# Input layer norms of two transformer blocks as per-tile stages, and one rotary table scaled later

## The chip, the cores and the metric

The kernel runs on the 8 cores of one Trainium2 chip, as one program with no traffic between the cores. Its time is the device time of the slowest core in microseconds (us).

## The reference, cut to what matters

```
x = x + linear_attention(layernorm(x))
x = x + ffn(layernorm(x))        # two transformer layers
x = x + time_mixing(layernorm(x))
x = x + ffn(layernorm(x))        # the same two layers again

layernorm(x): (x - mean) / sqrt(var + 1e-5)        # over 128 channels
layer:  h = shift_token(x); q, k, v = split(h @ wqkv)
        q, k = l2norm(q) * q_scale, l2norm(k) * k_scale
        q, k = rotary(q, k)                        # cos/sin tables by position
        x = x + local_attention(q, k, v) @ wo
        ... gated feed-forward with its own layer norm
```

x is 4 batches of 1024 tokens of 128 channels, all in fp32. Two cores share a batch; each computes tokens in tiles of 128 tokens (token on the partition, channel along the row).

## The kernel before

`hybrid_block` runs a chain of blocks. A block (`nc.Block()`) holds one instruction stream for each engine; all engines meet at its end before the next block starts. The order is: `linear_attention`; the first `transformer` (8 tiles, called the first pass below); time mixing (its own `layernorm` and three blocks); the second `transformer` (5 tiles, the second pass); the store. Each `transformer` is two blocks: `layernorm`, and then `transformer_layers`.

`layernorm` works in two groups of tiles. VectorE (DVE) takes `bn_stats` and `bn_aggr` for the group (L2224, L2228), GpSimd (POOL) adds the epsilon (L2246) and raises to the power -1/2 (L2249), and VectorE normalises each tile into `mem.ua` (`tensor_scalar`, L2234). Behind its two groups GpSimd writes zeros into one window of `kT`, into `v0` (128 x 2048) and into one column of `hT` (L2252). TensorE (PE) starts only in the next block.

`transformer_layers` is a software pipeline over 16 items (8 tiles in each of two layers) or 10 items (5 tiles). Each engine has a list of stages with a lag; a table `STEPS` gives every item a first step (0, 22, 48, 69, 94, 123, 171, 201, ... for 8 tiles; 0, 22, 49, 100, 124, ... for 5). A stage of an item stands at first step + lag, and an engine's stream is all its stages in the order of these steps; at equal steps the order of the list decides. The steps give an order alone, and no time. Every engine takes its stream strictly in order and waits on semaphores.

Stages of one item that matter here, by engine:

- PE: `transpose_u` (tile of `ua` into bank 0, L752), `queries_keys` (4 matmul records, L651, into banks 1 and 2), `transpose_k`, `transpose_q` (L697), `sims` (L742).
- DVE: `hT` (bank 0 to `hT`, L322 and L328), `rotate` (L385 to L387, reads banks 1 and 2 and `rope`), `sum_squares` (L367), `kT` (L393), `mask_and_max_0` and `_1` (L337, L342), `invert_sums` (L354), `update` (L400). A pair of tiles has `normalise` (L428), a `tensor_scalar` of the same shape as L2234.
- ACT: `squares` (L513, frees banks 1 and 2 together with `rotate`), `norms` (L535, L537), `qT` (L527), `exps` (L553).
- POOL: `clamp` (L266), `rotated_sum` (L271, 128 x 1024), `scale_qk` (L277, 128 x 1024), `scale_probs` (L254, 128 x 512).

`linear_attention` ends with a chain that leads to a mixing matrix: `linear` (L886) and `minus_absolute` (L893, both inputs in SBUF) on DVE for two halves of the tokens, exponential and logarithm on ACT (L1003, L1006), `softplus` (L899), products on PE (L1053), the mixing matrix and its transpose (`a_mixT_ready`, L950), and then `gated` (L908), output products and `residual` (L916). Beside this GpSimd multiplies the rotary tables of both layers by the scales: two products of 128 x 2048 (L978), one behind the other.

The load of the weights is issued by the sync engine in order, in one list; `f_done` and `b_done` (feed-forward and time-mixing weights) are waited for in the first and the second `layernorm` block.

Of the kernel before, what the change touches and what calls it, by code (L numbers as in the profile page):

```python
# [8 lines left out]
ALU = mybir.AluOpType  # L9
# [119 lines left out]
FF_SEMS = ("f_shifted", "f_hi_ready", "f_lo_ready", "f_stats", "f_var_ready", "f_eps_added",  # L129
# [28 lines left out]
class Stream:  # L158
# [7 lines left out]
    def __init__(self, first, base, group_base, v0_base, begin, group_step):  # L166
# [3 lines left out]
        self.v0_base = v0_base  # L170
        self.item_of = {k: g for g, k in enumerate(self.begin)}
# [11 lines left out]
    def at(self, g):  # L183

        return self.base + g + 1
# [44 lines left out]
def transformer_layers(nc, mem, f, sem, s, restart):  # L230
# [14 lines left out]
    with nc.Block() as block:  # L245

        @block.gpsimd
        def _(pool):
            pool_wait = Waits(pool, sem)

            def scale_probs(g, half):
# [43 lines left out]
            def add_bias(q):  # L295
# [7 lines left out]
                8: [  # L303
                    (items, 222, rotated_sum), (items, 235, clamp), (items, 305, scale_probs_0),
                    (items, 290, scale_probs_1), (groups, 65, add_bias), (items, 236, scale_qk),
                    (groups, 4, low), (groups, 18, rstd)],
                5: [
                    (items, 68, clamp), (groups, 25, low), (items, 78, rotated_sum), (groups, 79, add_bias),
# [5 lines left out]
        def _(dve):  # L314
            dve_wait = Waits(dve, sem)

# [138 lines left out]
            def output(q):  # L455
# [8 lines left out]
                8: [  # L464
                    (groups, 15, normalise), (groups, 0, stats), (items, 334, update),
# [4 lines left out]
                5: [  # L470
                    (items, 0, hT), (groups, 46, gate), (items, 31, sum_squares), (items, 91, mask_and_max_0),
# [6 lines left out]
        def _(sync):  # L478
            sync_wait = Waits(sync, sem)

            def shifted_values(g):
                sync_wait("v_ready", at(g))
# [104 lines left out]
        def _(pe):  # L587
# [144 lines left out]
            def sims(g):  # L732
                i = s.place(g)
                wait("qT_ready", at(g))
# [13 lines left out]
            def transpose_u(g):  # L748
                if s.layer(g):
                    wait("f_out_ready", group_at(s.group_with(g - s.count)))  # L750
                bank0_free()
# [88 lines left out]
def linear_attention(nc, mem, a, sem, xp_loaded, a_loaded, x_loaded, rope_loaded):  # L840
# [10 lines left out]
    with nc.Block() as block:  # L851
# [105 lines left out]
        def _(pool):  # L957
# [19 lines left out]
            for layer in range(DEPTH):  # L977
                nc.gpsimd.tensor_tensor(mem.rope[:, layer], a.rope_raw[:, :, :, :],  # L978
                                        a.qk_scales[:, layer].unsqueeze(1).to_broadcast([P, T, 4, D]),
                                        ALU.mult).then_inc(sem["a_ropes"], 1)  # L980

# [1224 lines left out]
def layernorm(nc, mem, sem, parts, base, addend=None, loaded=None, memsets=()):  # L2206
# [5 lines left out]
    with nc.Block() as block:  # L2212

        @block.vector
        def _(dve):
            def stats(g):
                first, last_tile = parts[g]
                tiles = slice(first, last_tile)
                if addend is not None:
                    nc.vector.tensor_tensor(mem.x[:, tiles], mem.x[:, tiles], addend[:, tiles, :],  # L2220
                                            ALU.add).then_inc(sem["l_summed"], 1)
                    dve.wait_ge(sem["l_summed"], at(g) - NG)
# [46 lines left out]
def hybrid_block(nc, arr, out):  # L2269
# [3 lines left out]
    with ExitStack() as ctx:  # L2273
# [13 lines left out]
        with ExitStack() as phase:  # L2287
# [21 lines left out]
            with semaphores(nc, A_SEMS) as sem_a:  # L2309
                nc.gpsimd.memset(mem.minus_half[:, :], -0.5).then_inc(sem_a["a_consts"], 1)  # L2310
                linear_attention(nc, mem, a, sem_a, xp_done, a_done, x_done, rope_done)

        def transformer(times, parts, ln_base, bases, addend, loaded):
            s = Stream(parts[0][0], *bases, *STEPS[T - parts[0][0]])
# [169 lines left out]
```

## Time and profile before

| | |
|---|---|
| median of 3 runs | 614.56 us (614.19 to 615.37) |
| the profiled execution's own time | 621.77 us |
| its span (core 5, the slowest) | 620.0 us |
| spans of all cores | 609.3 to 620.0 us |
| busy on core 5: PE, DVE, ACT, POOL | 463.7, 407.5, 298.0, 287.7 us |
| `linear_attention` on core 5 | up to 52.7 us |
| first `layernorm` block | from 53.7 to 60.4 us |
| first `transformer_layers` | from 60.7 to 271.4 us |
| last `layernorm` block | from 461.8 to 467.3 us |
| last `transformer_layers` | from 467.6 to 616.3 us |

All positions are in us from the first instruction of core 5, unless a core is named. A busy share says nothing of what bounds the kernel, since the blocks have different limits. In a line of the timeline the first number is the start, the second the duration, and what stands in brackets is how long the engine was idle before and what ended that. A record of an instruction that was held back by another engine can be longer than its work.

### The profile page before, as it was taken

What the parts mean: (1) busy time and instruction counts of PE and PEld (TensorE: products, weight loads), DVE (VectorE), ACT (ScalarE), POOL (GpSimd) and SP (SyncE); (2) the same over time, 40 slices, a digit from 0 to 9 for tenths busy, and PEclk for the clock granted to TensorE, in tenths of its full rate; (3) what the DMA queues carried; (4) which work ended last, traced back from release to release, by engine and by line L of the source; (5) the groups of instructions that cost most, each with busy time, mean ns of one, the idle gap of its engine ahead of it and who ended that gap; (6) DMA issues with size and microseconds to landing.
All of it is one profiled execution on the core that took longest, in us unless ns stands there. A gap on an engine that the chain in (4) does not pass through costs nothing. (4 is left out here: it accounts for less than half of the span.)

```text
span 620.0 us, 15968 instructions; the slowest of 8 cores (609.3 to 620.0 us)
## 1 busy us (share of the span) xinstructions
PE 463.7 (75%) x6394; PEld 338.1 (55%) x6394; DVE 407.5 (66%) x1045; ACT 298.0 (48%) x908; POOL 287.7 (46%) x381
## 2 busy tenths in 40 slices
PE   2643588999778999837993389898735598866986
PEld 1443246777446777733552267676521356743775
DVE  3545579886798886654545878774364786468754
ACT  0420159887348987112245346553200487435971
POOL 2702358773466684124232974510142665237831
PEclk9967589999988999976797578989755899999999
DMA  7910001110001110000000000000000011000110
GB/s 224 281 49 1 0 22 34 42 27 11 0 20 34 36 35 11 1 1 1 0 2 1 3 4 5 4 5 4 2 2 0 0 41 34 6 1 19 36 26 23
DMA packets 11114, 16.22 MB, mean 26 GB/s; under 512 B 2336, under 2 KB 6304, under 8 KB 10912
## 3 DMA queue, kind: packets, MB, share of 16 engines
q1 hardware_dynamic: 11040, 15.20, 9.4%
q8 instruction: 51, 0.84, 0.6%
q14 instruction: 23, 0.19, 0.1%
HBM read 8.57 MB, written 0.33 MB: 14 GB/s over the span
## 5 line engine op out<-in xcount | busy, mean ns | idle before, releaser
L553 ACT ACTIVATE probs<-logits,neg_max 128x128 f32<-128x128 f32 x208 | 80.9, 393 | 7.4 <-DVE neg_max L342 7.3
L651 PE MATMUL bank<-wqkv,hT 128*128 128x512 f32 x104 | 63.1, 738 | 24.2 <-DVE rot_s L387 19.1
L271 POOL TENSOR_TENSOR rot_c<-rot_c,rot_s 128x1024 f32<-128x1024 f32 x26 | 61.3, 2359 | 21.0 <-DVE rot_s L387 21.0
L254 POOL TENSOR_TENSOR probs<-probs,sums 128x512 f32<-128x512 f32 x52 | 54.0, 1040 | 32.6 <-DVE sums L354 32.6
L277 POOL TENSOR_TENSOR rot_c<-rot_c,rnorm 128x1024 f32<-128x1024 f32 x26 | 49.5, 1903 | 26.9 <-ACT rnorm L537 25.9
L513 ACT ACTIVATE sq<-bank 128x1024 f32<-128x1024 f32 x26 | 26.5, 1020 | 73.0 <-PE bank L651 72.9
L651 PEld LDWEIGHTS bank<-wqkv,hT 128*128 128x128 f32 x104 | 21.3, 227 | 48.9 <-issue 43.6
L337 DVE TENSOR_TENSOR logits<-bank,mask 128x512 f32<-128x512 f32 x52 | 35.4, 681 | 9.6 <-PE bank L742 9.4
L758 PE MATMUL bank<-hnT,w 128*128 128x256 f32 (+1 forms) x168 | 38.7, 372 | 2.4 <-DVE rot_s L387 1.8
L553 ACT ACTIVATION_READ_ACCUMULATOR probs<-logits,neg_max 128x1 f32 x208 | 39.6, 191 | 0.0
L742 PE MATMUL bank<-kT,qT 64*64 64x128 f32 x832 | 30.5, 287 | 11.1 <-ACT qT L527 8.0
L342 DVE TENSOR_REDUCE neg_max<-logits 128x4 f32<-128x512 f32 x52 | 35.7, 686 | 1.8
L634 PE MATMUL bank<-ident,probs 128*128 128x128 f32 x208 | 31.8, 282 | 6.5 <-DVE kT L393 4.2
L385 DVE TENSOR_TENSOR rot_c<-bank,rope 128x1024 f32<-128x1024 f32 x26 | 31.7, 1219 | 2.5 <-ACT sq L513 2.2
L742 PEld LDWEIGHTS bank<-kT,qT 64*64 64x64 f32 x832 | 24.0, 139 | 16.9 <-ACT qT L527 9.9
L688 PE MATMUL bank<-pT,v 128*64 128x64 f32 x832 | 31.0, 226 | 1.9 <-ACT pT L499 1.3
L688 PEld LDWEIGHTS bank<-pT,v 128*64 128x64 f32 x832 | 27.6, 137 | 8.2 <-issue 7.1
L499 ACT COPY pT<-bank 128x512 f32<-128x512 f32 x52 | 29.0, 579 | 6.0 <-PE bank L634 5.8
L758 PEld LDWEIGHTS bank<-hnT,w 128*128 128x128 f32 x168 | 27.3, 181 | 7.8 <-issue 2.6
L367 DVE TENSOR_REDUCE ss<-sq 128x16 f32<-128x1024 f32 x26 | 31.3, 1205 | 0.0
L634 PEld LDWEIGHTS bank<-ident,probs 128*128 128x128 f32 x208 | 23.4, 143 | 14.0 <-DVE kT L393 6.9
L697 PEld LDWEIGHTS bank<-ident,rot_c 128*128 128x128 f32 x208 | 24.8, 147 | 11.2 <-issue 8.3
(287 smaller groups left out, 1184.1 us busy)
## 6 DMA issues: line engine op xcount, KB each, us to landing
v<-v SPq DMA_DIRECT2D x48, 128.0 KB, 2.3
wqkv<-in_wqkv_dram SPq DMA_DIRECT2D x1, 1536.0 KB, 14.3
rope_raw<-in_rope_dram SPq DMA_DIRECT2D x1, 1024.0 KB, 9.0
w<-in_w_dram SPq DMA_DIRECT2D x1, 682.0 KB, 15.2
a_x<-in_x_own_dram SPq DMA_DIRECT2D x2, 256.0 KB, 4.3
x_res<-in_x_ring_dram SPq DMA_DIRECT2D x1, 512.0 KB, 10.4
wo<-in_wo_dram SPq DMA_DIRECT2D x1, 512.0 KB, 16.8
a_weights<-in_a_w_dram SPq DMA_DIRECT2D x1, 448.0 KB, 5.0
```

Of the source, the lines that this page charges most:

```text
L254: nc.gpsimd.tensor_tensor(f.probs[:, g % 4, heads], f.probs[:, g % 4, heads], f.sums[:, g % 4, 1, heads].unsqueeze(2).to_broadcast([P, H / ...
L271: nc.gpsimd.tensor_tensor(f.rot_c[:, g % 2], f.rot_c[:, g % 2], f.rot_s[:, g % 2], ALU.add).then_inc(sem["rot_summed"], 1)
L277: nc.gpsimd.tensor_tensor(f.rot_c[:, g % 2], f.rot_c[:, g % 2], f.rnorm[:, g % 4, :].unsqueeze(2).to_broadcast([P, 16, D]), ALU.mult).then ...
L337: nc.vector.tensor_tensor(f.logits[:, r, heads], mem.bank67[:, half * 512:(half + 1) * 512].rearrange("p (h k) -> p h k", h=H // 2), mem.m ...
L342: nc.vector.tensor_reduce(f.neg_max[:, g % 4, heads], f.logits[:, r, heads], AX.X, ALU.max, negate=True).then_inc(sem[f"max_ready_{half}"], 1)
L385: nc.vector.tensor_tensor(out_c, qk, table(0, 0), ALU.mult)
L553: last = nc.scalar.activation(f.probs[:, g % 4, h, :], f.logits[:, g % 2, h, :], ACT.Exp, bias=f.neg_max[:, g % 4, h:h + 1], accum_out=f.s ...
L634: last = nc.tensor.transpose(mem.bank45[:, h * P:(h + 1) * P], f.probs[:, g % 4, h, :], mem.ident[:, :])
L651: last = nc.tensor.matmul(mem.bank12[:, a * 512:(a + 1) * 512], f.hT[:, c0:c0 + P], mem.wqkv[:, s.layer(g), a * 512:(a + 1) * 512], start= ...
L688: last = nc.tensor.matmul(mem.bank3[e * D:(e + 1) * D, c * P + w * W:c * P + (w + 1) * W], v[:, g % 4, cols], f.pT[:, g % 2, 4 * e + c, w ...
L742: last = nc.tensor.matmul(mem.bank67[w * W:(w + 1) * W, e * 512 + c * P:e * 512 + (c + 1) * P], f.qT[rows, g % 2, c, w * W:(w + 1) * W], f ...
L758: last = nc.tensor.matmul(bank[0:m, c * 256:c * 256 + width * P], mem.w1[:, layer, half * HID + c0:half * HID + c0 + m], f.hnT[:, q % 2, 0 ...
```

## The change

The `layernorm` block ahead of each `transformer_layers` is gone. Its work is now in the pipeline, for the items of layer 0: on DVE `input_stats` (`bn_stats`, `bn_aggr` of one tile) and `normalise_input` (`tensor_scalar`), on POOL `input_rstd` (two instructions on one column), and `transpose_u` waits for `n_ready`. The two large memsets are a POOL stage `clear` of the first item, between `input_rstd` of item 0 and of item 1, and the small one is DVE's first instruction; `sims` and the copies of `v0` wait for `n_cleared`. The second layer's rotary product on POOL waits for `a_mixT_ready`. Both waits for weights move to a sync stream of `linear_attention`.

```diff
+            def input_rstd(g):
+                if s.layer(g) == 0:
+                    t, n = s.tile(g), s.before + g + 1
+                    pool_wait("n_var", n)
+                    nc.gpsimd.tensor_scalar(mem.rstd[:, t:t + 1], mem.moments[:, t, 1:2], LN_EPS, None,
+                                            ALU.add).then_inc(sem["n_eps"], 1)
+                    pool_wait("n_eps", n)
+                    nc.gpsimd.tensor_tensor(mem.rstd[:, t:t + 1], mem.rstd[:, t:t + 1], mem.minus_half[:, 0:1],
+                                            ALU.pow).then_inc(sem["n_rstd"], 1)
+
+            def clear(g):
+                if g == 0:
+                    nc.gpsimd.memset(f.kT[:, :, T, :], 0.0)
+                    nc.gpsimd.memset(f.v0[:, :, :], 0.0).then_inc(sem["n_cleared"], 1)
...
                 8: [
+                    (items, 128, input_rstd), (items, 138, clear),
                     (items, 222, rotated_sum), (items, 235, clamp), (items, 305, scale_probs_0),
...
                 5: [
+                    (items, -43, input_rstd), (items, -33, clear),
                     (items, 68, clamp), (groups, 25, low), (items, 78, rotated_sum), (groups, 79, add_bias),
...
+            nc.vector.memset(f.hT[:, s.first * P:s.first * P + 1], 0.0)
+
+            def input_stats(g):
+                if s.layer(g) == 0:
+                    t = s.tile(g)
+                    nc.vector.bn_stats(mem.stats[:, t, :], mem.x[:, t, :]).then_inc(sem["n_stats"], 1)
+                    dve_wait("n_stats", s.before + g + 1)
+                    nc.vector.bn_aggr(mem.moments[:, t, :], mem.stats[:, t, :]).then_inc(sem["n_var"], 1)
+
+            def normalise_input(g):
+                if s.layer(g) == 0:
+                    t = s.tile(g)
+                    dve_wait("n_rstd", s.before + g + 1)
+                    nc.vector.tensor_scalar(mem.ua[:, t, :], mem.x[:, t, :], mem.moments[:, t, 0:1], mem.rstd[:, t:t + 1],
+                                            ALU.subtract, ALU.mult).then_inc(sem["n_ready"], 1)
...
                 8: [
+                    (items, 113, input_stats), (items, 143, normalise_input),
...
                 5: [
+                    (items, -58, input_stats), (items, -28, normalise_input),
...
             def shifted_values(g):
+                sync_wait("n_cleared", 1 if s.before == 0 else 2)
...
             def sims(g):
                 i = s.place(g)
+                wait("n_cleared", 1 if s.before == 0 else 2)
...
                     wait("f_out_ready", group_at(s.group_with(g - s.count)))
+                else:
+                    wait("n_ready", s.before + g + 1)
...
             for layer in range(DEPTH):
+                if layer:
+                    pool.wait_ge(sem["a_mixT_ready"], 1)
                 nc.gpsimd.tensor_tensor(mem.rope[:, layer], a.rope_raw[:, :, :, :],
...
+        @block.sync
+        def _(sync):
+            for semaphore, count in later:
+                sync.wait_ge(semaphore, count)
...
             with ExitStack() as phase:
                 f = FfnMemory(nc, phase, times)
-                layernorm(nc, mem, sem, parts, ln_base, addend, loaded, [
-                    (f.kT[:, :, T, :], 0.0), (f.v0[:, :, :], 0.0), (f.hT[:, s.first * P:s.first * P + 1], 0.0)])
                 transformer_layers(nc, mem, f, sem, s, times == 0)
```

## Rows read from the trace of the kernel before

**Rows 1.** Head of the profile's page.
```profile
span 620.0 us, 15968 instructions; the slowest of 8 cores (609.3 to 620.0 us)
```
**Rows 2.** Timeline of linear attention, core 5: start, duration, engine, line, operation.
```profile
23.87 1.23 DVE L886 TENSOR_TENSOR a_lin<-bank,a_bias_row 128x1024 f32<-128x1024 f32 x1 [1.09 <-PE bank L1037]
...
24.86 4.66 POOL L978 TENSOR_TENSOR rope<-rope_raw,qk_scales 128x2048 f32<-128x2048 f32 x1
25.13 5.47 DVE L893 SCALAR_TENSOR_TENSOR a_log<-a_lin 128x1024 f32<-128x1024 f32 x1
...
31.77 1.23 DVE L893 SCALAR_TENSOR_TENSOR a_log<-a_lin 128x1024 f32<-128x1024 f32 x1
```
**Rows 3.** The same first L893, timelines of core 0 and of core 7.
```profile
26.40 3.54 DVE L893 SCALAR_TENSOR_TENSOR a_log<-a_lin 128x1024 f32<-128x1024 f32 x1
...
26.00 5.67 DVE L893 SCALAR_TENSOR_TENSOR a_log<-a_lin 128x1024 f32<-128x1024 f32 x1
```
**Rows 4.** Timeline of the first layer norm block and the pipeline's start, core 5.
```profile
53.69 0.87 DVE L2224 BATCH_NORM_STATS2 x_stats<-x_res 128x6 f32<-128x128 f32 x4 [0.98 <-PEq L2266]
...
57.69 0.31 POOL L2252 MEMSET kT<- 128x256 f32 x1
...
57.77 2.66 DVE L2234 TENSOR_SCALAR u_a<-x_res,x_moments,x_rstd 128x128 f32<-128x128 f32 x4 [0.21 <-POOL x_rstd L2249]
57.94 1.80 POOL L2252 MEMSET v<- 128x2048 f32 x1
...
61.24 0.28 DVE L322 COPY hT<-bank 64x128 f32<-64x128 f32 x1 [0.81 <-PE bank L752]
```
**Rows 5.** Single lines by source: durations are shortest/median/longest in ns.
```profile
L2224 DVE BATCH_NORM_STATS2 x_stats<-x_res x21: 259/276/295, 53.7 to 462.9; 128x6 f32<-128x128 f32 x21
...
L2228 DVE BATCH_NORM_AGGREGATE x_moments<-x_stats x21: 148/149/182, 54.6 to 463.4; 128x2 f32<-128x6 f32 x21
...
L2234 DVE TENSOR_SCALAR u_a<-x_res,x_moments,x_rstd x21: 327/341/2087, 56.4 to 467.0; 128x128 f32<-128x128 f32 x21
```
**Rows 6.** Stretches of core 5: length, busy time by engine, granted clock, DMA.
```profile
60.70:66.00 5.30, 4.44 (x6) 1.59 (x6) 0.66 (x3) 0.29 (x1) 0.00 (x0) 0.50 0.00 0
...
84.00:100.00 16.00, 12.32 (x111) 7.51 (x110) 15.71 (x28) 12.59 (x45) 12.37 (x10) 1.00 0.15 34
```
**Rows 7.** VectorE's groups in the first pipeline: count, busy us, mean ns.
```profile
L428 DVE TENSOR_SCALAR hn<-h,h_moments,h_rstd 128x128 f32<-128x128 f32 x16 | 7.7, 526 | 1.1 <-POOL h_rstd L292 1.0
```
**Rows 8.** Timeline of the last layer norm block, and one single-column power.
```profile
461.83 0.49 DVE L2224 BATCH_NORM_STATS2 x_stats<-x_res 128x6 f32<-128x128 f32 x2 [0.84 <-PEq L2266]
...
462.69 0.23 POOL L2246 TENSOR_SCALAR x_rstd<-x_moments 128x2 f32<-128x2 f32 x1 [8.84 <-DVE x_moments L2228]
...
468.13 0.28 DVE L322 COPY hT<-bank 64x128 f32<-64x128 f32 x1 [0.80 <-PE bank L752]
...
539.51 0.55 POOL L292 TENSOR_TENSOR h_rstd<-h_rstd,minus_half 128x1 f32<-128x1 f32 x1 [3.06 <-DVE h_rstd L419]
```
**Rows 9.** Timeline of the second pass's fill, items 0 to 2, core 5.
```profile
481.60 1.90 POOL L277 TENSOR_TENSOR rot_c<-rot_c,rnorm 128x1024 f32<-128x1024 f32 x1 [1.74 <-ACT rnorm L537]
...
483.41 1.21 DVE L367 TENSOR_REDUCE ss<-sq 128x16 f32<-128x1024 f32 x1
...
484.70 0.24 POOL L266 TENSOR_SCALAR ss<-ss 128x16 f32<-128x16 f32 x1 [1.20 <-DVE ss L367]
...
484.98 0.21 ACT L535 ACTIVATE rnorm<-ss 128x16 f32<-128x16 f32 x1 [3.46 <-POOL ss L266]
...
487.08 1.03 ACT L513 ACTIVATE sq<-bank 128x1024 f32<-128x1024 f32 x1 [1.65 <-PE bank L651]
...
488.36 1.22 DVE L385 TENSOR_TENSOR rot_c<-bank,rope 128x1024 f32<-128x1024 f32 x1
...
492.19 2.35 POOL L271 TENSOR_TENSOR rot_c<-rot_c,rot_s 128x1024 f32<-128x1024 f32 x1
...
493.13 0.68 DVE L393 COPY kT<-bank 128x512 f32<-128x512 f32 x1
```

More of the change, by code:

```diff
@@ L128 @@
             "oT_ready", "wo_done", "u_updated")
-FF_SEMS = ("f_shifted", "f_hi_ready", "f_lo_ready", "f_stats", "f_var_ready", "f_eps_added",
+FF_SEMS = ("n_stats", "n_var", "n_eps", "n_rstd", "n_ready", "n_cleared", "f_shifted", "f_hi_ready", "f_lo_ready", "f_stats", "f_var_ready", "f_eps_added",
            "f_rstd_ready", "f_normed", "f_hnT_done", "f_hnT_ready", "f_gate_done", "f_up_done", "f_gelu_ready",
@@ L170, in __init__ @@
         self.v0_base = v0_base
+        self.before = 0 if first == 0 else T
         self.item_of = {k: g for g, k in enumerate(self.begin)}
@@ L837, with linear_attention @@
           "a_bias_added", "a_ropes", "a_q_scaled", "a_consts")
-def linear_attention(nc, mem, a, sem, xp_loaded, a_loaded, x_loaded, rope_loaded):
+def linear_attention(nc, mem, a, sem, xp_loaded, a_loaded, x_loaded, rope_loaded, later):
     def banks(i):
@@ L2221, in stats @@
                                             ALU.add).then_inc(sem["l_summed"], 1)
-                    dve.wait_ge(sem["l_summed"], at(g) - NG)
+                    dve.wait_ge(sem["l_summed"], at(g))
                 for t in range(first, last_tile):
@@ L2310, in hybrid_block, with transformer @@
                 nc.gpsimd.memset(mem.minus_half[:, :], -0.5).then_inc(sem_a["a_consts"], 1)
-                linear_attention(nc, mem, a, sem_a, xp_done, a_done, x_done, rope_done)
-        def transformer(times, parts, ln_base, bases, addend, loaded):
-            s = Stream(parts[0][0], *bases, *STEPS[T - parts[0][0]])
+                linear_attention(nc, mem, a, sem_a, xp_done, a_done, x_done, rope_done, (f_done, b_done))
+        def transformer(times, first, bases):
+            s = Stream(first, *bases, *STEPS[T - first])
             with ExitStack() as phase:
                 f = FfnMemory(nc, phase, times)
-                layernorm(nc, mem, sem, parts, ln_base, addend, loaded, [
-                    (f.kT[:, :, T, :], 0.0), (f.v0[:, :, :], 0.0), (f.hT[:, s.first * P:s.first * P + 1], 0.0)])
                 transformer_layers(nc, mem, f, sem, s, times == 0)
@@ L2321, in transformer @@
             return s.at(n - 1), s.group_at(len(s.groups) - 1), [s.v0_copies(n - 4 + (slot - n) % 4) // 16 for slot in range(4)]
-        bases = transformer(0, sequence, 0, (0, 0, [0] * 4), None, f_done)
+        bases = transformer(0, 0, (0, 0, [0] * 4))
         with ExitStack() as phase:
@@ L2328, in hybrid_block @@
                 a.stage_one(nc, stage)
-                layernorm(nc, mem, sem, sequence, len(sequence), mem.ua, b_done)
+                layernorm(nc, mem, sem, sequence, 0, mem.ua)
                 with semaphores(nc, B1_SEMS) as sem_b:
@@ L2339, in hybrid_block @@
                     time_mixing_outputs(nc, mem, a, sem_b)
-        transformer(1, own, 2 * len(sequence), bases, None, None)
+        transformer(1, RESTART, bases)
         with nc.Block() as block:
```

## Prediction

> **What bounds the kernel now.** I read the page first, then timelines of the three places that the diff touches, then single lines. The span is 620.0 us on the slowest core and 609.3 on the fastest [rows 1]; the cores share nothing, so each place counts on every core, and the slowest core's own luck sets the reported time. The blocks follow one another, so a us won inside one is won at the end unless a later wait of the same block takes it back. Three things are to be seen. In linear attention DVE's first L893 takes 5.47 us where the second, of the same shape, takes 1.23 [rows 2]. In front of each pipeline PE does nothing while DVE and POOL make the layer norms: from DVE's first statistics at 53.69 to the first `hT` at 61.24 are 7.55 us [rows 4], and 6.30 in the second pass, 461.83 to 468.13 [rows 8]. And once the pipeline is full, DVE is the bound: busy 15.71 of 16 us from 84 to 100, against 12.32 for PE and 12.37 for POOL [rows 6].
>
> **The rotary product.** L893 runs with both inputs in SBUF while POOL's second product of 128 x 2048 runs from 24.86 to 29.52; it ends at 30.60, 1.08 us behind it [rows 2]. So it was held until POOL was done, and lost 5.47 - 1.23 = 4.24 us. L886, with one input in PSUM, ran in its 1.23 us although POOL's first product ended only at 24.86 [rows 2]. With the second product behind `a_mixT_ready`, L893 finds POOL idle. Everything behind it (exponential, logarithm, `softplus`, PE) is one chain, so the loss is regained in full: 4.2 us on core 5. The first L893 takes 3.54 us on core 0 and 5.67 on core 7, the smallest and the largest of the 8 cores [rows 3], so 2.3 to 4.4 us; the middle of the two is 3.3, which I take for a core at large. The moved product takes 4.66 us on POOL, beside PE's output products and L908 and L916, each with one input in PSUM like L886. I cost it at nothing: from L950 to the block's end at 52.7 are 10 us. If that cover fails, L908 waits for POOL and 3.5 us come back (a rival below). The Trainium skill (SBUF — State Buffer, Who interferes with whom) says that a DVE instruction with two SBUF inputs contends with a GpSimd instruction that reads SBUF, and one with at most one SBUF input outside the 2-port modes does not; by this rule L908 and L916 stay clear, and the trace agrees, with L893 at 5.47 us and L886 at 1.23.
>
> The waits for weights move to the sync stream of this block; the last load is issued near 30 us and the block ends past 48 even when 4.2 us shorter, so they cost nothing. If a load were late, the whole block end would wait.
>
> **The start of the first pass.** Count from DVE's first statistics, after the small memset that now stands there (between 0 and the 0.31 of the larger one [rows 4]; I take 0.1). Statistics and aggregate of one tile: 0.28 + 0.15 [rows 5] + 0.05 of handover, to 0.58. POOL: epsilon 0.23 and a one-column power 0.55 [rows 8], with 0.09 and 0.08 of handover, to 1.53. Now POOL's order is `input_rstd(0)`, `clear`, `input_rstd(1)`: the memsets, without a wait, take 57.69 to 59.74, 2.05 us [rows 4], to 3.58. In the trace the same memsets held the `tensor_scalar` behind them: four that should take 1.2 took 2.66 from 57.77 and one lasted 2.087 [rows 4, 5]; so item 0's `normalise_input` is late too. But what is queued decides: DVE's order is stats 0, 1, normalise 0, stats 2, normalise 1, `hT` 0. `hT(0)` stands behind `normalise_input(1)`, which waits for `input_rstd(1)`: 0.23 + 0.08 + 0.55, to 4.45; normalise 0.34; `hT(0)` at 4.87. Against 7.55 that wins 2.7 us, and not the whole block's 7. PE's clock there was granted at 0.50, the 1.2 GHz level, from 60.7 to 66 [rows 6], after its idle time; I leave it so.
>
> **What the first pass pays.** By the steps, the order on DVE puts item 2's normalise between `hT(1)` and `rotate(0)` (0.2 on the path), items 3 and 4's work and item 5's statistics where DVE waits for PE's slow first products (free), and normalise 5, 6, 7 and statistics 6, 7 behind `rotate(3)`, `kT(3)` and `inv13`, where DVE is full. Those cost 3 x 0.34 + 2 x 0.45 = 1.9. A `tensor_scalar` of this shape among POOL's long products has a mean of 0.526 against 0.341 undisturbed [rows 7, 5], so 0.2 each: 0.6. Sum 0.2 + 1.9 + 0.6 = 2.7. It cancels the 2.7 won. On POOL, `input_rstd(6)` and `(7)` stand ahead of `clamp(3)` and `clamp(4)` and wait for statistics behind `invert_sums_0` and `kT(3)`; `norms` on ACT comes up to 1 us later. ACT has 3.4 us idle in 16 [rows 6], so nothing for that.
>
> **The second pass.** The start is the same 4.87 against 6.30: 1.4 won. But POOL's order is ..., `input_rstd(3)`, `clamp(0)`, `rotated_sum(0)`, `input_rstd(4)`, `scale_qk(0)`, `clamp(1)`, and DVE has `input_stats(4)` only behind `sum_squares(1)`. In the old times `sum_squares(1)` ends at 484.62 [rows 9]; statistics to 485.1, `input_rstd(4)` to 486.1. `scale_qk(0)`, which ran at 481.60 [rows 9], now runs to 488.0, `clamp(1)` 0.24 to 488.25. Behind it on ACT, `norms(1)` (two records of 0.21) stands ahead of `squares(2)`, which so starts at 488.7 instead of 487.08, lasts 1.03, and `rotate(2)` starts at 489.75 instead of 488.36: 1.4 lost [rows 9]. Next, `rotated_sum(2)` moves with it, 2.35 us from 493.6 to 495.95, and `normalise_input(4)` stands ahead of `kT(1)`, which ran at 493.13 and would run at 494.5: the `tensor_scalar` is held till 495.95 and costs 0.3 more. That puts `kT(1)` at 496.2, another 1.7 later. Second pass: -1.4 + 1.4 + 1.7 = +1.7. Bounds: with neither delay reaching the path, -1.4; with both and nothing absorbed, +1.7. I take +1.4 to 1.7, as DVE is full behind it.
>
> **The sum.** Core 5: -4.2 + 0.0 + 1.7 = -2.5, from 621.77 to 619.3 for the profiled execution, which lies 7.2 above the median of the runs (its core 5 is an outlier). A core at large: -3.3 + 0.0 + 1.5 = -1.8. The runs' slowest core is some mixture; I take -2.1: 614.56 - 2.1 = 612.5.
>
> **Rivals.**
> 1. The forecast: attention gives 2.3 to 4.4, the norms give most of their gain back. 611.0 to 613.6. Chance 0.50.
> 2. The stages lie beside other work after all: the delay in the second pass is absorbed behind 512, and the norms fill DVE's gaps. Then 3.3 + 2.5 + 1.4 = 7.2 are won: 607.4; half of it 610. For it: idle time of DVE before layer 1. Against: 15.71 of 16 [rows 6]. Chance 0.12.
> 3. No change to be told: the clock of PE. The cold stretch at a pipeline's start runs at 0.50 [rows 6]; one more us of it in each pass, from the later second item, eats the 2: 613.4 to 615.7. Against: PE's pause ahead of each pass becomes shorter. Chance 0.16.
> 4. The moved rotary product collides with L908 after all: 43.6 is inside its 42.4 to 47.0, so 3.5 us of 4.2 go back, and the attention gives 0.7 or less: 614.56 - 0.7 + 1.5 = 615.4. Against: L886's 1.23 [rows 2]. Chance 0.07.
> 5. Slower: `normalise_input(5)` to `(7)` held by POOL. If POOL's next instruction follows without a gap, both must end, as with the two memsets: 2.35 + 1.90 = 4.25 a time [rows 9]. One such hold beyond the 0.6 counted uses up the 2.1; two give 614.56 - 2.1 + 2 x 3.6 less what is in the sum, about 618; one of 2.35 gives 615. For it: a longest of 2.087 [rows 5]. Against: the mean of 0.526. Chance 0.15, most of it near 615 to 616.
>
> The Trainium skill (SBUF — State Buffer, Who interferes with whom) makes rival 5 a rule: a `tensor_scalar` in a 2-port mode contends with any GpSimd instruction, and whoever starts first keeps the ports for the whole of it. By this rule the trace's 2.087 is the memset of 1.80 and what was left of its forerunner, and it agrees.
>
> **Range and chances.** A measurement of this kernel tells about 0.2% (1.2 us) from no change. Faster by more: rival 1 but for its upper end, and rival 2, 0.60. Within: 0.26. Slower: 0.14, from 4 and 5. The range 609.3 to 615.6 reaches to half of rival 2 and through 3 and 4; rival 1 alone is 611.0 to 613.6.
>
> **What would show it.** The first L893 at 1.2 us and `linear_attention` shorter by 2 to 4; L908 still 0.69. `hT(0)` 4.9 us behind the first statistics in both passes. From there to layer 1 the first pass longer by 2 to 3 us. In the second pass an idle POOL of some 4 us before `scale_qk(0)`, `rotate(2)` late, one input L-norm `tensor_scalar` near 1.7 us. Wrong would be: L908 at 3 us or more; `hT(0)` at 2 or at 7; three long holds in the first pass; or PE at 0.50 for longer than now.

## The result and the profile after the change

The changed kernel takes 612.75 us (median of 16 runs, 607.67 to 629.39), the kernel before 616.64 in 16 runs made beside it. The ratio is 0.9917, with an interval of 0.9893 to 0.9941: 5.1 us faster, between 3.6 and 6.6. Here and below a ratio is estimated from the executions in which no die ran slowed, so it need not be the quotient of the two medians, which here are 3.9 us apart. The forecast was faster by 2.1, counted from a kernel before of 614.56 us.

Positions below are of core 7, the slowest of the profiled execution; line numbers are those of the changed kernel (L932 is the old L893, L955 the old L916, L347 the old L2234). Differences between the kernels are medians over the eight cores, measured between the same two instructions in both traces; they come from one profiled execution of each.

Head of the page:

```profile
span 611.0 us, 15969 instructions; the slowest of 8 cores (604.8 to 611.0 us)
```

Timeline of linear attention (start, duration, engine, line, operation; in brackets the idle time before it and what ended it):

```profile
24.26 1.23 DVE L925 TENSOR_TENSOR a_lin<-bank,a_bias_row 128x1024 f32<-128x1024 f32 x1 [1.09 <-PE bank L1083]
25.52 1.23 DVE L932 SCALAR_TENSOR_TENSOR a_log<-a_lin 128x1024 f32<-128x1024 f32 x1
...
38.70 4.63 POOL L1019 TENSOR_TENSOR rope<-rope_raw,qk_scales 128x2048 f32<-128x2048 f32 x1 [14.36 <-DVE a_mixT L989]
```

and, for VectorE alone,

```profile
40.80 0.69 DVE L947 TENSOR_TENSOR a_o<-bank,a_g 128x512 f32<-128x512 f32 x1 [2.17 <-PE bank L1107]
...
48.50 0.69 DVE L955 TENSOR_TENSOR x_res<-x_res,bank 128x512 f32<-128x512 f32 x1 [5.31 <-PE bank L1124]
```

L932 takes 1.23 us, where core 5 of before had 5.47 [rows 2] and the cores ranged from 3.54 to 5.67 [rows 3]. GpSimd's second product now waits 14.36 us for the mixing matrix and then runs until 43.33, beside L947 (`gated`, the old L908), which keeps its 0.69. L955 starts only 5 us behind its end. The block ends 3.65 us earlier (52.10 to 48.29 for the median core).

Timeline of the start of the first pass:

```profile
51.10 0.06 DVE L334 MEMSET hT<- 128x1 f32 x1 [1.01 <-PEq L2312]
51.10 0.29 DVE L339 BATCH_NORM_STATS2 x_stats<-x_res 128x6 f32<-128x128 f32 x1
...
52.01 0.58 POOL L259 TENSOR_TENSOR x_rstd<-x_rstd,minus_half 128x1 f32<-128x1 f32 x1
52.54 0.31 POOL L264 MEMSET kT<- 128x256 f32 x1
52.63 2.05 DVE L347 TENSOR_SCALAR u_a<-x_res,x_moments,x_rstd 128x128 f32<-128x128 f32 x1 [0.55 <-POOL x_rstd L259]
52.79 1.80 POOL L265 MEMSET v<- 128x2048 f32 x1
...
54.86 0.56 POOL L259 TENSOR_TENSOR x_rstd<-x_rstd,minus_half 128x1 f32<-128x1 f32 x1
55.46 0.34 DVE L347 TENSOR_SCALAR u_a<-x_res,x_moments,x_rstd 128x128 f32<-128x128 f32 x1 [0.54 <-POOL x_rstd L259]
...
55.72 0.28 DVE L355 COPY hT<-bank 64x128 f32<-64x128 f32 x1
```

The first `hT` stands 4.62 us behind the first statistics, where before had 7.55 [rows 4]. The memsets hold the first normalise for 2.05 us, and the second waits for the power that stands behind them; `hT` comes right behind that. The two memsets follow each other without a pause, and on every core the normalise that starts within the first ends behind the second.

Timeline of the second pass's fill, the lines that answer to [rows 9]:

```profile
470.47 0.28 DVE L339 BATCH_NORM_STATS2 x_stats<-x_res 128x6 f32<-128x128 f32 x1
...
471.06 0.22 POOL L256 TENSOR_SCALAR x_rstd<-x_moments 128x1 f32<-128x1 f32 x1 [3.88 <-DVE x_moments L341]
...
471.89 1.90 POOL L293 TENSOR_TENSOR rot_c<-rot_c,rnorm 128x1024 f32<-128x1024 f32 x1
...
473.88 0.27 POOL L282 TENSOR_SCALAR ss<-ss 128x16 f32<-128x16 f32 x1
...
474.18 0.22 ACT L571 ACTIVATE rnorm<-ss 128x16 f32<-128x16 f32 x1 [6.72 <-POOL ss L282]
...
474.55 1.01 ACT L549 ACTIVATE sq<-bank 128x1024 f32<-128x1024 f32 x1
...
475.59 1.23 DVE L418 TENSOR_TENSOR rot_c<-bank,rope 128x1024 f32<-128x1024 f32 x1
...
479.44 2.35 POOL L287 TENSOR_TENSOR rot_c<-rot_c,rot_s 128x1024 f32<-128x1024 f32 x1
...
480.37 1.51 DVE L347 TENSOR_SCALAR u_a<-x_res,x_moments,x_rstd 128x128 f32<-128x128 f32 x1
...
481.80 0.68 DVE L426 COPY kT<-bank 128x512 f32<-128x512 f32 x1
```

Read from the top: GpSimd waits 3.88 us for the fifth tile's statistics, which stand on VectorE behind `sum_squares(1)`. Then `scale_qk(0)`, `clamp(1)`, `norms(1)`, `squares(2)` and `rotate(2)` follow, each started by the one before. At the end `normalise_input(4)` is held to within a tenth of the end of `rotated_sum(2)` (479.44 + 2.35), and `kT(1)` follows it.

The segments, before and after, as medians over the cores:

| segment | before | after | difference |
|---|---|---|---|
| start to the end of linear attention | 52.10 | 48.29 | -3.65 (median of the differences) |
| end of attention to first `hT` | 8.54 | 5.64 | -2.90 |
| first `hT` to `rotate(3)` | 27.89 | 27.49 | -0.40 |
| `rotate(3)` to `rotate(5)` | 14.49 | 16.07 | +1.58 |
| `rotate(5)` to `rotate(7)` | 22.84 | 22.82 | 0.0 |
| first `hT` to the end of the first pass | 208.38 | 208.55 | +0.2 |
| time mixing | 184.04 | 184.09 | 0.0 |
| its end to the second pass's first `hT` | 7.15 | 5.52 | -1.63 |
| `rotate(1)` to `rotate(2)`, second pass | 7.50 | 8.58 | +1.1 |
| `rotate(2)` to `kT(1)`, second pass | 4.77 | 6.21 | +1.4 |
| second pass, first `hT` to the end | 148.51 | 151.59 | +3.1 |

Attention, the two starts and the two passes add up to -3.65 - 2.90 + 0.2 - 1.63 + 3.1 = -4.9, against the 5.1 of the timed runs. That is a sum of medians: the whole spans of these two executions differ by 3.9 us for the median core (611.75 and 607.84), and the last row scatters by core, from 148.0 to 151.3 before and from 149.3 to 152.7 after (2.7 for the median of the differences). Up to the start of the second pass nearly everything that was won is kept; most of what is paid back is paid in the second pass.

### The profile page after: what moved, and what is told of

The parts are those of the page before. It is cut to its first block and busy times, and to the rows that moved or that the text cites. A ratio compares the mean times of both kernels' runs of the same rounds, so it can differ in the third digit from the quotient of the medians.

```text
span 611.0 us, 15969 instructions; the slowest of 8 cores (604.8 to 611.0 us)
## 1 busy us (share of the span) xinstructions
PE 461.8 (76%) x6394; PEld 335.0 (55%) x6394; DVE 406.4 (67%) x1047; ACT 298.1 (49%) x908; POOL 293.4 (48%) x397
## 5 line engine op out<-in xcount | busy, mean ns | idle before, releaser
L687 PE MATMUL bank<-wqkv,hT 128*128 128x512 f32 x104 | 67.3, 782 | 27.1 <-DVE rot_s L420 21.0
L270 POOL TENSOR_TENSOR probs<-probs,sums 128x512 f32<-128x512 f32 x52 | 54.0, 1041 | 33.6 <-DVE sums L387 33.6
L293 POOL TENSOR_TENSOR rot_c<-rot_c,rnorm 128x1024 f32<-128x1024 f32 x26 | 49.5, 1904 | 21.4 <-ACT rnorm L573 20.7
L779 PE MATMUL bank<-kT,qT 64*64 64x128 f32 x832 | 29.1, 277 | 11.3 <-ACT qT L563 8.2
L779 PEld LDWEIGHTS bank<-kT,qT 64*64 64x64 f32 x832 | 22.8, 133 | 17.1 <-issue 8.9
L797 PEld LDWEIGHTS bank<-hnT,w 128*128 128x128 f32 x168 | 26.9, 178 | 8.1 <-issue 2.6
L764 PEld LDWEIGHTS bank<-wo,oT 128*128 128x128 f32 x208 | 26.1, 191 | 8.7 <-issue 5.7
```

The costliest lines, as they stand in the source:

```text
L270: nc.gpsimd.tensor_tensor(f.probs[:, g % 4, heads], f.probs[:, g % 4, heads], f.sums[:, g % 4, 1, heads].unsqueeze(2).to_broadcast([P, H / ...
L293: nc.gpsimd.tensor_tensor(f.rot_c[:, g % 2], f.rot_c[:, g % 2], f.rnorm[:, g % 4, :].unsqueeze(2).to_broadcast([P, 16, D]), ALU.mult).then ...
L687: last = nc.tensor.matmul(mem.bank12[:, a * 512:(a + 1) * 512], f.hT[:, c0:c0 + P], mem.wqkv[:, s.layer(g), a * 512:(a + 1) * 512], start= ...
L779: last = nc.tensor.matmul(mem.bank67[w * W:(w + 1) * W, e * 512 + c * P:e * 512 + (c + 1) * P], f.qT[rows, g % 2, c, w * W:(w + 1) * W], f ...
L797: last = nc.tensor.matmul(bank[0:m, c * 256:c * 256 + width * P], mem.w1[:, layer, half * HID + c0:half * HID + c0 + m], f.hnT[:, q % 2, 0 ...
```

## The experiments

The theory after the result: attention and the layer norms both win. In the first pass the norm work costs little, since nothing holds it and DVE has room where it stands; in the second pass two places lose 2.5 us between them (1.1 and 1.4), both by where one tile's stages stand. Its rivals: the gain is attention's alone; the norms win nothing or lose; the first pass's late norm work is a loss that is hidden by luck; the held `tensor_scalar` is a matter of its own work and not of the neighbour on GpSimd.

The experiments ran on two other chips. On them the kernel before took 629.1 us (the first four experiments), 628.68 (the next four) and 631.36 (the last two). Ratios are to those.

### The rotary product alone

The kernel before, with one wait added:

```diff
             for layer in range(DEPTH):
+                if layer:
+                    pool.wait_ge(sem["a_mixT_ready"], 1)
                 nc.gpsimd.tensor_tensor(mem.rope[:, layer], ...
```

> The kernel before with one edit: the second rotary product waits for the mixing matrix. My theory: the first minus_absolute is no longer held and takes 1.2 us; linear attention ends 3.3 us earlier in the median of the cores (2.3 to 4.4), L908 stays at 0.69, and all later marks keep that lead but for the granted clock: ratio about 0.9945. Rival (the product now collides with gated): L908 at 3 us or more and under 1 us won. Rival (all of the change's gain is in the norms): no change.

Measured: 626.17 against 629.1, ratio 0.9956 (0.9918 to 0.9993), so 2.8 us faster. L893 and the end of the chain, on its slowest core:

```profile
25.64 1.76 DVE L893 SCALAR_TENSOR_TENSOR a_log<-a_lin 128x1024 f32<-128x1024 f32 x1
...
38.98 0.29 DVE L950 COPY a_mixT<-bank 128x128 f32<-128x128 f32 x1 [0.57 <-PE bank L1059]
```

This core's L893 is still 0.5 us too long; it is the longest of the eight, whose median is 1.23. GpSimd's first product, which is not moved, runs here from 21.65 to 26.31 and reaches into it. L908 stays at 0.69 us on all cores, and the starts of the two passes are those of the kernel before (8.54 and 7.15 us). So the wait for `a_mixT_ready` is a gain of its own, near the expected ratio of 0.9945, though its interval ends just below no change.

### The layer norms alone

The changed kernel without that wait:

```diff
             for layer in range(DEPTH):
-                if layer:
-                    pool.wait_ge(sem["a_mixT_ready"], 1)
```

> The changed kernel without the wait of the second rotary product. My theory: the first hT stands 2.7 us earlier behind the attention's end, the first pass pays 1.6 of it back by layer 1, the second starts 1.5 earlier and pays 2.0 back, so the norms alone are worth 0.5 to 1.5 us: ratio 0.9975 to 0.999. Rival (the norms' stages are hidden): 4 us and more, ratio 0.993. Rival (they cost more than they bring): ratio above 1.

Measured: 626.58 against the same 629.1, ratio 0.9959 (0.9928 to 0.9989), so 2.6 us faster. L932 is held again:

```profile
26.25 4.39 DVE L932 SCALAR_TENSOR_TENSOR a_log<-a_lin 128x1024 f32<-128x1024 f32 x1
```

The starts are the changed kernel's (5.63 and 5.52 us). The two parts give 2.8 + 2.6 = 5.4 us, and the whole change 5.1 on its chip: they add up. The norms are a gain of 0.7 to 4.5 us, where the prediction had them as a loss of 1.5. The expectation made after the result, a gain of 0.5 to 1.5, was too low as well, though the interval reaches into it.

### The fifth tile's norm earlier in the second pass

Statistics of the fifth tile to step 48 and its normalise to step 73, beside the fourth's; GpSimd's list is left alone:

```diff
-                    (items, -58, input_stats), (items, -28, normalise_input),
+                    (first_four, -58, input_stats), (first_four, -28, normalise_input),
+                    (fifth, 48 - s.begin[4], input_stats_4), (fifth, 73 - s.begin[4], normalise_input_4),
```

> The changed kernel; in the second pass alone the fifth tile's statistics stand ahead of hT(2) and its normalise ahead of kT(0). My theory (scale_qk(0) waits for the fifth tile's statistics, and its normalise is held by rotated_sum(2)): POOL's idle of 3.9 us before scale_qk(0) is gone, rotate(2) stands 1 us and kT(1) 2.3 us earlier behind the pass's first hT, and the end 2 us: ratio to before about 0.988 where the changed kernel has 0.9917. Rival (the second pass's loss is the granted clock, or DVE's added work of 0.8 us a tile): the marks behind hT stay or move by 0.3.

Measured: 621.27 against 629.1, ratio 0.9844 (0.9776 to 0.9912). From `rotate(1)` to `rotate(2)` are 7.25 us instead of 8.6, and from `rotate(2)` to `kT(1)` 4.78 instead of 6.2; the second pass takes 148.25 from its first `hT`, as the kernel before does (148.5). Timelines of its core 5, GpSimd and then VectorE:

```profile
478.37 0.22 POOL L256 TENSOR_SCALAR x_rstd<-x_moments 128x1 f32<-128x1 f32 x1
478.67 0.57 POOL L259 TENSOR_TENSOR x_rstd<-x_rstd,minus_half 128x1 f32<-128x1 f32 x1
479.20 1.90 POOL L293 TENSOR_TENSOR rot_c<-rot_c,rnorm 128x1024 f32<-128x1024 f32 x1
```

```profile
481.57 0.59 DVE L347 TENSOR_SCALAR u_a<-x_res,x_moments,x_rstd 128x128 f32<-128x128 f32 x2
...
486.10 1.22 DVE L427 TENSOR_TENSOR rot_c<-bank,rope 128x1024 f32<-128x1024 f32 x1
```

GpSimd's `input_rstd(4)` follows without a wait, and the two last normalises take 0.59 together in idle time of VectorE. Both losses of the second pass were these two places. They are 2.5 us up to `kT(1)`; at the pass's end 1.7 us of them are left on this chip, where the layer norms alone took 149.9 from the first `hT`, and that is the whole of the second pass's payback. The other runs agree: with the fifth tile moved, the pass takes 148.3 to 148.7 in three runs, and unmoved 149.8 to 151.7 in seven. Both places were changed at once, so how much each gives at the end is not shown. The interval of the ratio reaches that of the changed kernel; the gain is read from the segments.

### The memsets later

```diff
-                    (items, 128, input_rstd), (items, 138, clear),
+                    (items, 128, input_rstd), (items, 200, clear),
...
-                    (items, -43, input_rstd), (items, -33, clear),
+                    (items, -43, input_rstd), (items, 10, clear),
```

> The changed kernel; clear stands on POOL behind input_rstd(3) in the first pass and behind input_rstd(2) in the second. My theory (the start of a pass is set by the memsets of 2.05 us between input_rstd(0) and (1), on POOL and through the ports): the first normalise takes 0.35 instead of 2.05 us and hT(0) stands at 2.8 us behind the first statistics instead of 4.6, in both passes, and the end 3 to 4 us earlier: ratio to before about 0.985. Rival (the start is set by the power's latency and the handovers): hT(0) moves by under 0.5 us. Rival (the clear then holds the next normalise or sims): hT(0) early, rotate(0) not.

Measured: 622.5 against 629.1, ratio 0.988 (0.9799 to 0.9961). Timelines of its core 4, VectorE and then GpSimd:

```profile
53.03 0.34 DVE L347 TENSOR_SCALAR u_a<-x_res,x_moments,x_rstd 128x128 f32<-128x128 f32 x1 [0.56 <-POOL x_rstd L259]
...
54.13 0.28 DVE L355 COPY hT<-bank 64x128 f32<-64x128 f32 x1
```

```profile
56.40 1.80 POOL L265 MEMSET v<- 128x2048 f32 x1
```

The first `hT` comes 2.6 us behind the first statistics, 2.0 sooner than in the changed kernel, in both passes. In the first pass 0.7 of it goes back before `rotate(3)` (28.23 us from `hT` instead of 27.52 in the changed kernel on the other of these chips); in the second the memset holds the third normalise for 2.05 us where VectorE would wait for PE anyway, and nothing goes back up to `kT(1)`. So the memsets cost each start 2.0 us, as counted ahead. How much of it reaches the end the time does not tell: the interval overlaps that of the changed kernel.

### Tiles 5 to 7 normalised while the first pass fills

Their statistics go to steps 213 to 215, GpSimd's part to 235, the normalises to 238 and 239, that is, between `sum_squares` of item 1 and `kT(1)`:

```diff
-                    (items, 113, input_stats), (items, 143, normalise_input),
+                    (early, 113, input_stats), (early, 143, normalise_input),
+                    (late5, 213 - s.begin[5], input_stats_5), ...
+                    (late5, 238 - s.begin[5], normalise_input_5), ...
```

> The changed kernel; in the first pass the statistics, roots and normalise of tiles 5, 6 and 7 stand in the fill (statistics ahead of hT(2), roots ahead of scale_qk(0), normalise ahead of kT(0)), where DVE waits for PE. My theory (the first pass pays 0.9 to 1.6 us between rotate(3) and rotate(5), because DVE is full there): that stretch goes back from 15.8 to 14.9 or less and nothing before it grows, the end 0.9 to 1.6 us earlier than the changed kernel. Rival (the payment is in POOL's order, roots ahead of clamp): the same. Rival (DVE's gaps in the fill are no gaps, or POOL holds the normalise there): the stretch up to rotate(3) grows by what is saved.

Measured: 622.44 against 628.68, ratio 0.9915 (0.9877 to 0.9954); the unaltered changed kernel beside it has 0.9931, so about 1.0 us of the expected 0.9 to 1.6, with intervals that overlap. From `rotate(3)` to `rotate(5)` are 14.91 us on all cores, the value with the old norms on these chips, instead of 15.80 on five cores of the changed kernel and 16.84 on three; but from `hT` to `rotate(3)` 27.95 instead of 27.52. On its core 2:

```profile
71.57 0.65 DVE L361 TENSOR_SCALAR u_a<-x_res,x_moments,x_rstd 128x128 f32<-128x128 f32 x1
...
72.09 2.35 POOL L299 TENSOR_TENSOR rot_c<-rot_c,rot_s 128x1024 f32<-128x1024 f32 x1
...
72.75 2.28 DVE L361 TENSOR_SCALAR u_a<-x_res,x_moments,x_rstd 128x128 f32<-128x128 f32 x3
```

Two normalises are held here (one for 0.65 us, to the end of a `scale_qk` that ran from 70.23; one by `rotated_sum`: three take 2.28 us where 1.0 would do), at a time when VectorE waits for PE. The place behind `rotate(3)` costs 0.9, or 1.9 on some cores, and 0.4 of it is given back ahead of `rotate(3)`. At the pass's end only 0.3 is left (218.45 us from `hT` against 218.73): nothing that the time can tell.

### All three moves

The edits of the last three experiments together.

> All three moves together (fifth tile early in the second pass, clear late in both, tiles 5 to 7 in the fill of the first). My theory: they add: 2.0 + 2.0 from the starts, 2 from the second pass, 1 from the first, so 6 to 7 us under the changed kernel: ratio to before about 0.981. Rival (they share one wait, or PE's cold clock gives part back): 3 to 4 us under it.

Measured: 616.24 against 628.68, ratio 0.982 (0.9786 to 0.9853). Starts 3.64 and 3.52 us, `rotate(3)` to `rotate(5)` 14.91, `rotate(1)` to `rotate(2)` 7.50, `rotate(2)` to `kT(1)` 4.78. The ratio expected was 0.981. At their ends, the first pass takes 217.5 us from its first `hT` and the second 148.7, as with the old norms on these chips (217.4 and 148.5): nothing of the starts' gain is paid back any more.

### The rotary product on `softplus`

The changed kernel, but the second product waits for the second exponential instead. It then starts behind the first logarithm and runs beside `softplus` (L938, both inputs in SBUF).

```diff
-                    pool.wait_ge(sem["a_mixT_ready"], 1)
+                    pool.wait_ge(sem["a_exp"], 2)
```

> The changed kernel; the second rotary product starts when both exponentials are done, so that it runs while DVE does softplus (two inputs in SBUF) and not beside gated and residual (one in SBUF). My theory (two SBUF inputs against a GpSimd product that reads SBUF: one waits for the whole of the other): the first softplus record is 4 to 5 us instead of 1.2, and linear attention 3 to 4 us longer than the changed kernel's 48.3 to 49. Rival (only minus_absolute, or two writers, collide): softplus stays at 1.2.

Measured: 627.42 against 628.68, ratio 1.0001 (0.9982 to 1.0021). GpSimd, the source row of L938 (shortest, median, longest in ns) and VectorE:

```profile
30.79 4.64 POOL L1019 TENSOR_TENSOR rope<-rope_raw,qk_scales 128x2048 f32<-128x2048 f32 x1 [6.66 <-ACT a_log L1049]
```

```profile
L938 DVE SCALAR_TENSOR_TENSOR a_qk<-a_lin,a_log x2: 1212/3017/4822, 31.7 to 36.4; 128x1024 f32<-128x1024 f32 x2
```

```profile
26.00 1.23 DVE L932 SCALAR_TENSOR_TENSOR a_log<-a_lin 128x1024 f32<-128x1024 f32 x1
...
31.69 5.96 DVE L938 SCALAR_TENSOR_TENSOR a_qk<-a_lin,a_log 128x1024 f32<-128x1024 f32 x2 [2.07 <-ACT a_log L1052]
```

L932 is undisturbed (2.33 us on one core, where the first product reaches into it, and 1.23 on the others), and L938 has one instruction of 4.82 us (4.7 to 4.8 on all cores), which starts 0.9 behind the product's start and ends 1.1 behind its end. Attention ends at 54.24 instead of 49.05. That is 1.1 later than in the kernel with the layer norms alone (53.09), so attention's gain is gone and a part of the norms' with it. Up to the transposed mixing matrix (L989) the median core is 3.9 us later than in the changed kernel, for a hold of 3.6: there the hold costs about what it lasts. The other 1.3 lie behind it, where this kernel's cores were granted a clock of 0.56 to 0.72 in place of 0.57 to 0.81. What decides on the hold is which VectorE instruction the product meets. The Trainium skill (SBUF — State Buffer, Who interferes with whom) says that a VectorE instruction with two SBUF inputs contends with a GpSimd instruction that reads SBUF, and that one with at most one such input outside the 2-port modes does not. The rows agree: 4.82 us for L938 here, 0.69 for L947 under the same product in the changed kernel.

### The changed kernel again

> The changed kernel itself, beside the three others on the same chip: ratio near 0.992, first hT 4.6 us behind the first statistics, rotate(3) to rotate(5) at 15.8, the fifth tile's normalise near 1.5 us in the second pass.

Measured: 624.96 against 628.68, ratio 0.9931 (0.9897 to 0.9966). The interval overlaps that of the first chip. The values for segments are medians: by core the first pass's `rotate(3)` to `rotate(5)` takes either 15.8 or 16.84. Starts 5.63 and 5.52 us, `rotate(3)` to `rotate(5)` 15.80, `rotate(1)` to `rotate(2)` 8.62, `rotate(2)` to `kT(1)` 6.20.

### The normalises seven steps later in the first pass

```diff
-                    (items, 113, input_stats), (items, 143, normalise_input),
+                    (items, 113, input_stats), (items, 150, normalise_input),
```

> The changed kernel; in the first pass every normalise stands 7 steps later on DVE, so tile 5's falls behind invert_sums_1(0), which releases scale_probs_1(0) on POOL, and tile 6's behind rotate(5), which releases rotated_sum(5). My theory (a tensor_scalar from SBUF is held by the GpSimd product that is running, and it cost nothing in the changed kernel because the places fell into POOL's pauses): one or two of these records grow from 0.33 to 1.2 us or more, rotate(3) to rotate(7) grows by as much, 1 to 3 us. Rival (full DVE time alone counts, not the place): records stay at 0.33 and the stretch at the changed kernel's.

Measured: 624.12 against 631.36, ratio 0.985 (0.981 to 0.989). The one new hold, VectorE and then GpSimd on its core 7:

```profile
104.14 0.90 DVE L347 TENSOR_SCALAR u_a<-x_res,x_moments,x_rstd 128x128 f32<-128x128 f32 x1
```

```profile
103.05 1.90 POOL L293 TENSOR_TENSOR rot_c<-rot_c,rnorm 128x1024 f32<-128x1024 f32 x1 [1.23 <-ACT rnorm L573]
104.91 1.04 POOL L270 TENSOR_TENSOR probs<-probs,sums 128x512 f32<-128x512 f32 x1
```

Only `normalise_input(6)` now meets a long product, and is held until that ends (0.89 to 1.34 us by core, instead of 0.32); 5 and 7 stay at 0.32 to 0.39. In exchange a hold is gone that the changed kernel has in its fill: tile 4's normalise takes 1.05 us there, to the end of a `rotated_sum`, and 0.34 here. The first `hT` comes 0.5 us sooner, as it now stands ahead of `normalise_input(1)`. The stretch from `rotate(3)` to `rotate(7)`, which was expected to grow by 1 to 3 us, does not: 42.7 us on three cores and 43.8 on three, the two values of the changed kernel; the last two cores ran here at a higher granted clock.

So the mechanism of rival 5 exists, but the hold of 0.6 to 1.0 us cost no time that the segments show. The ratio lies even below the changed kernel's interval (0.9897 to 0.9966). It rests on three executions, the changed kernel was not run beside it, and the kernel before was 2.7 us slower here than in the previous set, while the medians of the two kernels are alike (624.12 and 624.96): whether this order is better is open.

The rows also answer rival 5's condition that two products without a gap hold a normalise to the end of both. Here L270 follows L293 without a gap, and the normalise ends at 105.04, 0.09 behind L293 and 0.9 ahead of L270's end, and likewise on the other cores. The hold of 0.65 us in the experiment on tiles 5 to 7 ends the same way, at 72.22, though `rotated_sum` follows at 72.09. The two memsets do hold it to the end of the second; why they differ was not tried.

### All three moves, again

> The three moves together once more with more rounds: ratio to before 0.978 to 0.986 as in its first run (0.982). Rival (the first run was a lucky draw of the granted clock): 0.988 or more.

Measured: 617.14 against 631.36, ratio 0.979 (0.9741 to 0.9839). The fill of the second pass on its core 4:

```profile
476.15 0.59 DVE L361 TENSOR_SCALAR u_a<-x_res,x_moments,x_rstd 128x128 f32<-128x128 f32 x2
...
480.48 1.21 DVE L452 TENSOR_TENSOR rot_c<-bank,rope 128x1024 f32<-128x1024 f32 x1
```

Twice, this version is some 2% faster than the kernel before; both intervals lie below the changed kernel's own of 0.9897 to 0.9966 on these chips. It is the fastest version run.

## Why the prediction was partly right

The sign was right, the time lay in the range, and each place was found; the size of the gain was not right: 2.1 us forecast, 5.1 measured (3.6 to 6.6). That the time came out at 612.75 where 612.5 was forecast is luck: the forecast started from 614.56, the median of 3 runs, and the kernel before had 616.64 in 16, and those 2.1 us hide most of the gain that was missed. By its steps:

- **The rotary product, -3.3:** right. Measured -3.65 at the block's end, 2.8 in time on its own. Of the 3.65 about 3.0 are there at the mixing matrix (L989, 41.61 to 38.59 for the median core). The rest is uneven by core: from there to the block's end the cores take 8.0 to 11.9 us before and 9.2 to 11.8 after, the longer the lower their granted clock (1.00 to 0.59 and 0.84 to 0.60), so the 0.35 beyond the forecast need not be the rotary product's. By core L932 is 2.32 to 4.44 us shorter, as the bounds of 2.3 to 4.4 had it. The cover was there: L947 at 0.69 beside the product. L955, which the forecast also put beside it, starts behind its end and was not put to the test. Rival 4 is out.
- **The start of the first pass, -2.7:** right. `hT(0)` at 4.62 us was put at 4.87; measured -2.90. The memsets ahead of `input_rstd(1)`, and not the missing block, set it, and the later memsets gave exactly their 2.0 us.
- **What the first pass pays, +2.7:** this is the term that was mis-sized. It measured +1.2 up to `rotate(7)` and +0.2 at the pass's end on the first chip; on the others, +0.9 (the norms alone) and +1.3 (the changed kernel) up to `rotate(7)`, and +1.3 and +1.4 at the end (217.36 with the old norms, 218.64 and 218.73 with the new). Its parts: ahead of `rotate(0)` 0.15, put at 0.2. DVE work behind `rotate(3)`: 1.58 (0.9 or 1.9 by core on the other chips), put at 1.9; tile 7's part cost nothing. The holds of normalises 5, 6 and 7: 0, put at 0.6. They took 0.34, 0.32 and 0.32 us; each found GpSimd idle, at a short instruction or at the very end of one. The one long hold was tile 4's, 1.05 us, in the fill, where the forecast counted its work as free. The mean of 0.526 [rows 7] was taken from instructions at other places, and a hold depends on the place. And up to `rotate(3)` 0.55 were won which the prediction did not have (below).
- **The second pass, -1.4 + 1.4 + 1.7:** right in each link, a little large: -1.63, +1.1, +1.4. GpSimd's wait of 3.88 us was put at 4, the held normalise of 1.51 at 1.7. That together they reach the end is shown by the fifth tile's experiment, which took both away: the pass then took as long as before. On the first chip 3.1 us were paid, as put at 3.1; on the others 1.3 to 3.2 by run, where the fifth tile was not moved.
- **The sum:** for a core at large it was -1.8, and the segments give -4.9. The misses are 2.5 us from the first pass, 0.35 from attention and 0.2 from each start; the delays of the second pass have none. So on the first chip 1.5 us of the 2.5 lie ahead of `rotate(7)`, and the other 1.0 behind it (below). The layer norms as a part were put at +1.5 and measured at -2.6 (-4.5 to -0.7) by themselves. Rival 1 was the right case for the second pass and rival 2 for the first, and the gain lies between theirs. (Rival 2's sum has 2.5 for the first start, which was worked out as 2.7.)

The 0.55 us lie between `rotate(0)` and `rotate(3)`: the forecast left PE's clock at 0.50 for the start, and rival 3 had it as a loss. Stretches of 2 us on core 7 of both kernels, 12 to 16 us behind the first `hT`, before and then after (length, busy time by engine, granted clock, DMA share, GB/s):

```profile
71.60:73.60 2.00, 0.54 (x2) 0.18 (x1) 1.77 (x4) 1.23 (x3) 0.66 (x1) 0.50 0.00 0
73.60:75.60 2.00, 0.49 (x1) 0.50 (x2) 2.00 (x4) 0.00 (x0) 1.80 (x2) 0.50 0.00 0
```

```profile
67.70:69.70 2.00, 0.53 (x3) 0.14 (x1) 1.60 (x4) 1.34 (x3) 0.65 (x2) 0.85 0.00 0
69.70:71.70 2.00, 0.32 (x1) 0.30 (x2) 2.00 (x4) 0.00 (x0) 1.80 (x2) 1.00 0.00 0
```

Before, this core's clock stays at 0.50, the 1.2 GHz level, until 79.3 us; after, it comes up to 1.00, the 2.4 GHz level, once in between. But it does that on three cores of the kernel before too. Core 6 of before, 13 to 16 us behind its first `hT`:

```profile
73.00:76.00 3.00, 0.71 (x2) 0.34 (x3) 3.00 (x4) 0.26 (x2) 2.44 (x2) 1.00 0.00 0
```

The way from `rotate(0)` to `rotate(3)` follows the number of these brief rises, whichever kernel it is: 22.37 to 22.53 us on the five cores of before that have none, 21.95 to 22.03 with one (cores 1, 4 and 6 of before, 0, 1, 6 and 7 of after), and 21.47 to 21.63 with two (cores 2 to 5 of after, the first rise some 5 us behind the first `hT`). With one rise both kernels take the same, so the order of the instructions is not what won the 0.55. What PE did ahead of it: its pause before the pass is 5.37 us on all cores, where it was 8.78. The pause alone does not decide, as all eight cores of before had the same one; what does is open, and no experiment set the clock apart. Open too is why 1.0 more came back between `rotate(7)` and the end of the first pass on the first chip: two stretches there take either of two lengths by core (38.0 or 39.2, and 15.9 or 17.6), and the changed kernel's cores had none of the longer ones. On the other chips they did not vanish as clearly.

## What to carry to other kernels

When a block is dissolved into a pipeline, follow what each in-order queue has ahead of the moved work: here one tile's norm at the wrong places cost up to 3 us, and two memsets ahead of a power 2.0 us at each start; moving both, and the norms of three more tiles, made a gain of 0.8% into one of 2%. A hold of VectorE by GpSimd is priced by which two instructions meet at that place, and neither by a mean over other places nor by how much of both engines is busy. The duration of the moved work is neither the forecast nor a bound: in the first pass 1.9 us of it behind `rotate(3)` cost 1.6 on one chip and 0.9 or 1.9 by core on the others, and in the second pass one tile's 0.8 us cost 2.5 up to `kT(1)`, by what waited behind it. And compare a forecast time with the kernel before as measured beside the change, not with its first few runs.

## What the runs showed of the hardware

The same program finds another granted clock on other chips. The stretch from 100 to 120 us, in the changed kernel on the first chip and on another:

```profile
100.00:120.00 20.00, 20.00 (x273) 15.59 (x273) 17.98 (x40) 17.91 (x68) 15.01 (x13) 1.00 0.17 38
```

```profile
100.00:120.00 20.00, 20.00 (x233) 15.33 (x232) 15.78 (x35) 16.09 (x58) 13.54 (x12) 0.81 0.12 28
```

PE is busy throughout in both, and at 0.81 it gets through 233 matmul records where it had 273. From `rotate(5)` to `rotate(7)` are 26.9 us there against 22.8, with old and new norms alike: PE is the bound of that stretch, and norm work on VectorE costs 0.9 or 1.9 ahead of it, by core, instead of 1.6; whether by the same cause was not tried. The Trainium skill (TensorE: Matmul & The Clock Gate, Part 1) knows of a peak-current limiter that takes a die to 13/16 of the full clock; the trace agrees with 0.81 as the value, and no run here shows what sets it off. It does not agree with the whole die: in the run with the normalises seven steps later, cores 4 and 5 kept the full clock, while all the others, 6 and 7 of the same die among them, had 0.81. Core 4 there:

```profile
100.00:120.00 20.00, 19.49 (x271) 15.14 (x264) 18.23 (x39) 17.41 (x65) 14.79 (x12) 1.00 0.14 33
```

These two took 23.6 us from `rotate(5)` to `rotate(7)`, the other six 26.9.

A held VectorE record also covers what is queued behind it: beside the normalise of 2.05 us from 52.63, the trace has the statistics behind it from 52.89, for 1.79 us instead of 0.29, both until 0.09 behind the memset's end. Of two overlapping records on one engine, the durations are therefore not to be added.
